# Gathering 8 of every 56 edge columns by one-hot matmuls instead of by indirect DMA, in a graph network kernel

## The chip, the cores and the metric

The kernel runs on 1 core of one Trainium2 chip. The metric is the device time of one execution in microseconds (us). A core has five engines that run side by side, each with its own instruction stream: TensorE (PE; its weight loads are PEld), VectorE (DVE), ScalarE (ACT), GpSimd (POOL) and SyncE (SP). They order each other through semaphores. SP and POOL start the DMA transfers.

## The reference

A node table `x` of 12500 rows by 32 features goes through four layers over the same 200000 edges. Every layer takes h = relu(layernorm(x)), reads h at each edge's source (`src`), makes a message, reduces the messages of each destination (`dst`, sorted) and adds the result to x.

- Layer 0: relu([h[src], h[dst], edge_attr] W1 + b1) W2 + b2, reduced by the maximum per destination.
- Layer 1 (attention): e = leaky(s_src[src] + s_dst[dst]), a softmax of e over the edges of each destination, and the sum of h[src] times its weight.
- Layer 2: an equivariant product of h[src], h[dst] and an edge vector, with weights made per edge by a small network, summed per destination.
- Layer 3: two graph convolutions: `xw = x @ W; msgs = norm[:, None] * xw[row]; out = segment_sum(msgs, col)`, each followed by a relu.

The change concerns the reading of one table row per edge, `h[src]` and `xw[row]`, in layer 1 and in the two convolutions.

## The kernel before

The 200000 edges, padded to 200704, lie as 128 partitions by 1568 columns (`J`). A partition holds 1568 consecutive edges of the sorted list. They are worked through in 28 chunks (`NCH`) of 56 columns (`JC`). Passes are numbered by k: 0 is the edge network, 1 the attention, 2 the equivariant layer, 3 and 4 the two convolutions. The instruction streams are written out by hand, one function per engine; there is no planner, and every wait is a `wait_ge` on a named semaphore. `chunks(eng, body)` writes out chunks 0 and 1 and then loops over the other 26, two chunks per turn (`Fori`), with two buffers b = 0, 1.

How one pass of k = 1, 3, 4 works:

- The node table is stored to DRAM in four groups (`store_table`, line 315), and SP then loads the source indices of a chunk into `idx[:, b]` (`load_idx`, line 339). From chunk 2 on, this load waits for DVE to be done with that buffer (`weighted` in the attention, `scanned` in the convolutions; `body1` line 378, `body3` line 419).
- POOL issues one indirect DMA per column (`gather`, line 463; the instruction is recorded at line 437, in `take`). It fetches 128 table rows, one per partition, 34 words wide in the attention and 32 in the convolutions, into column j of `zin[:, b]`. 56 of them make a chunk.
- DVE waits for all 56 (`gathered{k}_{b}`), then runs segmented scans along the columns, one instruction of 56 elements per feature: 32 in a convolution (`segment_part`, line 1036; its scan is line 1042), 33 in the attention (`body1`, lines 1132 to 1166), where six short instructions, an exponential on ACT (line 612) and a product (line 1158) come before them. The result goes to `zout[:, b]`, which SP stores to DRAM (`later_store`).
- The convolutions read the scan's mask from PSUM (banks 6 and 7), not from SBUF.
- After the last chunk: a carry is passed over the partitions, POOL fetches and mends one row per partition and then fetches the last row of each node with 100 indirect DMAs (`fix_and_fetch`), and DVE updates x.

PE and ACT have almost nothing to do in these passes. At the very start, a histogram of the destinations is made by comparisons on DVE against PSUM (line 964) and matmuls (line 716), beside the first gathers. Pass 0 gathers all 56 columns in its own way (`gather_nodes0`, line 445), and pass 2 interleaves the gather with arithmetic on POOL (`take_rows`, `split_rest`, `split_low`); neither is touched.

## Time and profile before

| | us |
|---|---|
| median of 3 runs | 12687.44 (12684.13 to 12691.82) |
| the profiled execution, its own time | 12693.71 |
| its span, first to last instruction | 12691.9 |

| engine | busy us | share of the span | instructions |
|---|---|---|---|
| PE | 3973.5 | 31% | 21586 |
| DVE | 5000.0 | 39% | 9782 |
| ACT | 3117.6 | 25% | 10327 |
| POOL | 9030.8 | 71% | 9050 |

Busy time counts an engine's own instructions. An issue gap (time in which the engine waits for nothing that the profile shows) is not in it. A timeline row gives the start, the duration, the engine, the source line, the operation with output<-input, the count, and in brackets the idle time before it and what ended it. PEclk is the granted TensorE clock as a share of 2.4 GHz: 0.50 is the lower level of 1.2 GHz.

### The profile page before, as it was taken

Reading aid. Unit: us, or ns where it says so; the run is one execution under the profiler, and the core shown is the slowest. Engines: PE = TensorE matmul, PEld = TensorE weight load, DVE = VectorE, ACT = ScalarE, POOL = GpSimd, SP = SyncE. Lnnn points to the kernel's source line nnn. Section 1 sums busy time; section 2 is a strip of 40 time slices with the busy share of each in tenths; the row PEclk is TensorE's granted clock in tenths of the full one; section 3 lists DMA queues with packets and bytes.
Section 4 is the critical chain, followed back from the end, with each engine's and each line's share of the span. In section 5 each row is a group of like instructions: output and inputs, shape, how many; then the busy total and the mean of one; then the engine's idle time right before and its main releaser. Section 6 shows DMA issues by size and latency. Waiting matters only on the chain.

```text
span 12691.9 us, 88183 instructions
## 1 busy us (share of the span) xinstructions
PE 3973.5 (31%) x21586; PEld 2299.5 (18%) x21586; DVE 5000.0 (39%) x9782; ACT 3117.6 (25%) x10327; POOL 9030.8 (71%) x9050
## 2 busy tenths in 40 slices
PE   2299988000000003666666666500000012000000
PEld 2155544000000002333333333300000001000000
DVE  9533322211111125999999999811010111010101
ACT  0043433000000004777777777600000000000000
POOL 6777776677777777667667667477777776777776
PEclk9966755555555557999999999855555555555555
DMA  3145533011111111111111111011111111111111
GB/s 117 24 57 65 74 52 45 17 27 30 26 29 27 26 33 23 28 29 27 25 29 29 24 29 29 15 24 28 25 28 25 28 21 25 25 28 25 28 25 26
DMA packets 933334, 411.32 MB, mean 32 GB/s; under 512 B 765754, under 2 KB 903751, under 8 KB 932670
## 3 DMA queue, kind: packets, MB, share of 16 engines
q1 hardware_dynamic: 655994, 264.32, 9.7%
q0 software_dynamic: 276928, 142.45, 8.0%
q8 instruction: 145, 2.38, 0.1%
q14 instruction: 267, 2.18, 0.1%
HBM read 236.20 MB, written 169.99 MB: 32 GB/s over the span
## 4 chain that ended last, share of the span: by engine, by line
POOL 53%; issue 23%; DVE 13%; PE 5%; ACT 4%; DMA 1%; DVEq 1%; ACTq 0%; POOLq 0%; SPq 0%
POOL zin L437 35%; POOL ea L437 5%; ACT prod L667 4%; POOL fetched L437 4%; DVE prod L1282 3%; DVE att L1292 3%; PE psum L830 3%; DVE fetched L1292 3%; POOL spread L442 2%; POOL dst_rows L437 2%; POOL att L437 2%; POOL qtemp L437 2%; DVE zout L1042 2%; DVE zin L1067 1%; PE psum L835 1%
## 5 line engine op out<-in xcount | busy, mean ns | idle before, releaser
L437 POOL DMA_INDIRECT zin<-table,idx x6272 | 6091.3, 971 | 2020.6 <-issue 1900.3
L830 PE MATMUL psum<-wz,tz 128*128 128x400 bf16 x6272 | 1487.8, 365 | 1134.2 <-DVE prod L1282 1132.6
L1042 DVE TENSOR_TENSOR_SCAN zout<-psum,carry,zin 128x56 f32<-128x56 f32 (+1 forms) x1792 | 409.3, 310 | 3559.1 <-DMA zin<-table,idx 3559.1
L560 ACT ACTIVATE tz<-psum 128x512 bf16<-128x512 bf16 (+4 forms) x1205 | 856.5, 757 | 2725.7 <-PE psum L853 2121.1
L753 PE MATMUL psum<-ident,carry 128*32 128x128 f32 (+1 forms) x5 | 2.0, 401 | 4152.0 <-DVE carry L1046 4152.0
L667 ACT ACTIVATE prod<-psum,hid 128x48 f32<-128x48 f32 x6272 | 1262.2, 391 | 100.7 <-PE psum L835 80.5
L1282 DVE TENSOR_TENSOR prod<-psum,hid 128x768 f32<-128x768 f32 x1176 | 1081.2, 946 | 229.9 <-ACT hid L677 196.5
L830 PEld LDWEIGHTS psum<-wz,tz 128*128 128x128 bf16 x6272 | 597.4, 104 | 1755.3 <-DVE prod L1282 1264.8
L437 POOL DMA_INDIRECT ea<-table,src_idx x728 | 688.9, 946 | 221.8 <-issue 221.8
L835 PE MATMUL psum<-wz,tz 128*128 128x384 bf16 x3136 | 834.2, 350 | 0.0
L753 PEld LDWEIGHTS psum<-ident,carry 128*32 128x32 f32 (+1 forms) x5 | 0.5, 106 | 4152.8 <-DVE carry L1046 4152.8
L790 PE MATMUL psum<-ident,kcols 128*34 128x128 f32 x1 | 0.4, 398 | 2265.2 <-DVE kcols L1170 2265.2
L1292 DVE TENSOR_REDUCE fetched<-prod 128x96 f32<-128x1536 f32 x392 | 682.3, 1740 | 0.6 <-ACT prod L667 0.6
L1292 DVE TENSOR_REDUCE att<-prod 128x96 f32<-128x1536 f32 x392 | 682.5, 1741 | 0.0
L1146 DVE TENSOR_TENSOR ea<-zin,ea 128x56 f32 (+1 forms) x28 | 7.2, 257 | 1648.2 <-DMA zin<-table,idx 1648.2
L782 PEld LDWEIGHTS psum<-w,hid 64*128 64x128 f32 x3136 | 565.5, 269 | 464.0 <-issue 453.5
L775 PE MATMUL psum<-tz,w 96*64 96x512 f32 x784 | 632.8, 902 | 0.3 <-ACT tz L560 0.3
L437 POOL DMA_INDIRECT fetched<-rows,end_idx x500 | 500.1, 1000 | 157.9 <-issue 150.9
L782 PE MATMUL psum<-w,hid 64*128 64x32 f32 x3136 | 611.0, 349 | 0.0
L532 POOL TENSOR_TENSOR rest<-zin,ea 128x768 f32<-128x768 f32 x196 | 323.7, 1652 | 369.5 <-ACT ea L560 367.0
L612 ACT ACTIVATE psum<-qtemp 128x112 f32<-128x112 f32 x28 | 7.5, 268 | 2097.4 <-DVE qtemp L1151 2097.4
L539 POOL TENSOR_TENSOR ea<-rest,ea 128x768 bf16<-128x768 f32 x196 | 323.8, 1652 | 271.5 <-ACT ea L560 268.8
(242 smaller groups left out, 6679.6 us busy)
## 6 DMA issues: line engine op xcount, KB each, us to landing
rows<-zout SPq DMA_DIRECT2D x112, 896.0 KB, 3.8
zin<-table,idx POOLq DMA_INDIRECT x6272, 2.4
rows<-zout SPq DMA_DIRECT2D x28, 952.0 KB, 3.8
spread<-ea SPq DMA_DIRECT2D x33, 784.0 KB
zin<-in_a SPq DMA_DIRECT2D x28, 896.0 KB, 10.3
zin<-spread SPq DMA_DIRECT2D x28, 896.0 KB, 16.5
dst_rows<-spread SPq DMA_DIRECT2D x28, 896.0 KB
ea<-table,src_idx POOLq DMA_INDIRECT x728
```

Of the source, the lines that this page charges most:

```text
L437: return pool.indirect_dma_start(out=dst, out_offset=None, in_=src, in_offset=bass.IndirectOffsetOnAxis(ap=index, axis=0))
L532: pool.tensor_tensor(rest, zrow(b, ZW)[:, v * V:(v + 1) * V, :].rearrange("p j (s f) -> p (j s) f", s=3), parts[:, (b + v) % 2, :, 0, :], ...
L539: pool.tensor_tensor(parts[:, (b + v) % 2, :, 2, :], rest, parts[:, (b + v) % 2, :, 1, :], ALU.subtract).then_inc(sem("split2"), 1)
L560: return act.activation(dst, src, ACT.Copy)
L667: ins = act.activation(by_hidden[0][:, :, :, k], by_hidden[1][:, :, :, k], ACT.Copy, scale=hid[:, 0, 48 + k:49 + k])
L775: pe.matmul(bank[2 + g % 2][0:64, :], w01[:, :], tz[0:ZW, g % 2, 0:512], start=True, stop=True).then_inc(sem("hidden0"), 1)
L782: ins = pe.matmul(bank[4 + g % 2][:, j * F:(j + 1) * F], hid[0:64, g % 2, j * P:(j + 1) * P], w02[:, :], start=True, stop=True)
L830: ins = pe.matmul(y[:, place[j], 1, 0:NB], rows_[1 + r], wz[q][:, NA + r * NB:NA + (r + 1) * NB], start=(r == 0 and q == 0), stop=(r == 1 ...
L835: ins = pe.matmul(y[:, place[j], 0, 0:NA], rows_[0], wz[q][:, 0:NA], start=(q == 0), stop=(q == 1))
L1042: ins = scan(o[:, :, f], marks[:, cols(c)], src[:, :, f], carry[:, f:f + 1], op0, op1)
L1282: tt(prod[:, j].rearrange("p (a o k) -> p a o k", a=2, k=16), y[:, place[j], :, 0:NA].rearrange("p a (o k) -> p a o k", k=16), hid[:, 0, 1 ...
L1292: dve.tensor_reduce(eo[b][:, G * g + 2 * q:G * g + 2 * q + 2, :].rearrange("p j w -> p (j w)"), prod[:, 2 * q:2 * q + 2].rearrange("p j (o ...
```

## The change

In passes 1, 3 and 4 POOL gathers the first 48 (`POOLED`) columns of each chunk. The last 8 (`PICKS`) are gathered by TensorE from a copy of the table in SBUF:

- A row number s is split once per edge into s = 14 q + r (`prepare_picks`): `high_of` holds q, `low_of` holds r. The table's rows lie so that 7 ways of 128 partitions hold 14 rows each (`load_whole`, one DMA per pass, 7 x 14 x 34 or x 32 words per partition, into `fetched`). It is split into three bf16 parts whose sum is the fp32 value (`split_whole`: two ACT copies and two DVE subtractions, in turn).
- For one column: ACT writes the identity scaled by q (`show_diagonal`). PE multiplies it with ones, so that each partition sees the q of all 128 edges (`show`). DVE compares this with the row's own number for each of the 7 ways and writes a one-hot matrix of 128 x 896 in bf16 (`one_hot`). PE runs 7 x 3 matmuls that accumulate 14 candidate rows per edge in PSUM (`pick`). DVE multiplies them by the one-hot of r and sums over the 14 (`choose`), into the same place of `zin` that the indirect DMA would have filled.
- Diagonals, shown numbers, one-hot matrices and PSUM results have two buffers each. DVE issues the one-hot of column q+1 ahead of the choice for column q.
- DVE's scans of chunk c-1 are cut into parts that stand between the picks of chunk c: three parts of 11 scans in the attention, four parts of 8 in a convolution; those of the last chunk follow its picks.
- SP loads the indices of chunks 0 and 1 before the table is stored, instead of after.

The diff, cut to its core:

```diff
+PICKS = 8
+POOLED = JC - PICKS
+WAYS, LOW = 7, 14
...
+        table_w = {1: AW, 3: F, 4: F}
+        def whole(k):
+            return fetched[:, 0:WAYS * LOW * table_w[k]]
+        def thirds(k):
+            n, lo = WAYS * LOW * table_w[k], JC * AW
+            both = zin[:, 0, lo:lo + n].bitcast(BF16)
+            return [t.rearrange("p (c v) -> p c v", c=WAYS) for t in
+                    (both[:, 0:n], both[:, n:2 * n], zin[:, 1, lo:lo + n // 2].bitcast(BF16))]
+        hot_rows = [dst_rows[:, 448 * q:448 * (q + 1)].bitcast(BF16).rearrange("p (c e) -> p c e", c=WAYS)
+                    for q in range(2)]
+        ones = dst_rows[:, 896:1024]
+        diag = [dst_rows[:, 1024 + P * q:1024 + P * (q + 1)] for q in range(2)]
+        low_hot = [dst_rows[:, 1280 + PICKS * LOW * q:1280 + PICKS * LOW * (q + 1)].rearrange(
+            "p (r v) -> p r v", r=PICKS) for q in range(2)]
+        lines = [hid[:, q, :] for q in range(2)]
+        shown_p = [bank[q][:, 0:P] for q in range(2)]
+        picked_p = [bank[4 + q] for q in range(2)]
...
+            def load_whole(k):
+                sp.wait_ge(sem("table_stored"), 16 * NGR * (k + 1))
+                sp.dma_start(whole(k).rearrange("p (c v) -> p c v", c=WAYS),
+                             table[k][0:P * WAYS * LOW].rearrange("(c m v) w -> m c (v w)", c=WAYS, m=P)
+                             ).then_inc(sem("whole_loaded"), 16)
...
+            for b in range(2):
+                load_idx(1, b, b)
             store_table(1, att[:, :])
+            load_whole(1)
             def body1(i, b, c):
-                hold(sp, sem("weighted"), c - 1)
-                load_idx(1, b, c)
+                if not isinstance(i, int):
+                    hold(sp, sem("weighted"), c - 1)
+                    load_idx(1, b, c)
...
+                sp.wait_ge(sem("scanned"), NCH * k)
+                for b in range(2):
+                    load_idx(k, b, b)
                 store_table(k, h[:, :, :].rearrange("p t f -> p (t f)"))
+                load_whole(k)
                 def body3(i, b, c):
-                    hold(sp, sem("scanned"), NCH * k + c - 1)
-                    load_idx(k, b, c)
+                    if not isinstance(i, int):
+                        hold(sp, sem("scanned"), NCH * k + c - 1)
+                        load_idx(k, b, c)
...
-                    for j in range(JC):
+                    for j in range(POOLED):
...
+            def split_whole(k, n):
+                act.wait_ge(sem("whole_loaded"), 16 * n)
+                hi, mid, lo = thirds(k)
+                t = whole(k).rearrange("p (c v) -> p c v", c=WAYS)
+                copy(hi, t).then_inc(sem("whole_high"), 1)
+                act.wait_ge(sem("whole_rest"), n)
+                copy(mid, t).then_inc(sem("whole_mid"), 1)
+            def show_diagonal(k, q, odd):
+                after(act, sem(f"shown{k}"), q - 1)
+                act.activation(diag[odd], ident[:, :], ACT.Copy,
+                               scale=high_of[:, slice(q, q + 1) if isinstance(q, int) else bass.ds(q, 1)]
+                               ).then_inc(sem(f"diagonal{k}"), 1)
+            def show_chunk(k, c, then=None):
+                for r in range(PICKS):
+                    show_diagonal(k, c * PICKS + r + 1, (r + 1) % 2)
+                    if r == 4 and then:
+                        then()
...
+            split_whole(1, 1)
+            act.wait_ge(sem("picks_ready"), 1)
+            show_diagonal(1, 0, 0)
+            def exponentials(b, c):
                 act.wait_ge(sem("logits"), c + 1)
                 act.activation(weights[b], scales[:, b], ACT.Exp).then_inc(sem("weights_ready"), 1)
+            def body1(i, b, c):
+                show_chunk(1, c, None if isinstance(c, int) and c == 0 else lambda: exponentials(1 - b, c - 1))
             chunks(act, body1)
+            exponentials(1, NCH - 1)
...
+            def show(k, q, odd):
+                pe.wait_ge(sem(f"diagonal{k}"), q + 1)
+                after(pe, sem(f"onehot{k}"), q - 1)
+                pe.matmul(shown_p[odd], ones, diag[odd], start=True, stop=True).then_inc(sem(f"shown{k}"), 1)
+            def pick(k, q, odd):
+                pe.wait_ge(sem(f"onehot{k}"), q + 1)
+                after(pe, sem(f"chosen{k}"), q - 1)
+                n = LOW * table_w[k]
+                for way in range(WAYS):
+                    for third in range(3):
+                        ins = pe.matmul(picked_p[odd][:, 0:n], hot_rows[odd][:, way, :], thirds(k)[third][:, way, :],
+                                        start=(way == 0 and third == 0), stop=(way == WAYS - 1 and third == 2))
+                ins.then_inc(sem(f"picked{k}"), 1)
+            def pick_layer(k, n):
+                pe.wait_ge(sem("whole_split"), n)
+                show(k, 0, 0)
+                def body(i, b, c):
+                    for r in range(PICKS):
+                        show(k, c * PICKS + r + 1, (r + 1) % 2)
+                        pick(k, c * PICKS + r, r % 2)
+                chunks(pe, body)
+            pick_layer(1, 1)
...
+            def prepare_picks(n):
+                s = lines[0][:, 0:NQ].rearrange("p (c r) -> p c r", r=PICKS)
+                t = lines[1][:, 0:NQ]
+                q, r = high_of[:, 0:NQ], low_of
+                link(dve.tensor_copy(s, src_idx[:, :].rearrange("p (c j) -> p c j", j=JC)[:, :, POOLED:]))
...
+                mark(dve.memset(ones, 1.0), "picks_ready", n)
+            def split_whole(k, n):
+                hi, mid, lo = thirds(k)
+                t = whole(k).rearrange("p (c v) -> p c v", c=WAYS)
+                dve.wait_ge(sem("whole_high"), n)
+                mark(tt(t, t, hi, ALU.subtract), "whole_rest", n)
+                dve.wait_ge(sem("whole_mid"), n)
+                mark(tt(lo, t, mid, ALU.subtract), "whole_split", n)
+            def one_hot(k, q, odd):
+                dve.wait_ge(sem(f"shown{k}"), q + 1)
+                after(dve, sem(f"picked{k}"), q - 1)
+                tt(hot_rows[odd], shown_p[odd].unsqueeze(1).broadcast_to([P, WAYS, P]),
+                   part_row[:, :].unsqueeze(2).broadcast_to([P, WAYS, P]), ALU.is_equal
+                   ).then_inc(sem(f"onehot{k}"), 1)
+            def choose(k, b, c, r, w):
+                q, n, odd = c * PICKS + r, LOW * table_w[k], r % 2
+                dve.wait_ge(sem(f"picked{k}"), q + 1)
+                if r == 0:
+                    dve.wait_ge(sem(f"low_hot{k}"), c + 1)
+                line = lines[odd][:, 0:LOW * w].rearrange("p (v w) -> p v w", w=w)
+                tt(line, picked_p[odd][:, 0:n].rearrange("p (v w) -> p v w", v=LOW)[:, :, 0:w],
+                   low_hot[b][:, r, :].unsqueeze(2).broadcast_to([P, LOW, w]), ALU.mult
+                   ).then_inc(sem(f"chosen{k}"), 1)
+                dve.wait_ge(sem(f"chosen{k}"), q + 1)
+                dve.tensor_reduce(zrow(b, table_w[k])[:, POOLED + r, 0:w], line.rearrange("p v w -> p w v"),
+                                  AX.X, ALU.add).then_inc(sem(f"chosen_row{k}"), 1)
+            def pick_layer(k, w, slots, part):
+                one_hot(k, 0, 0)
+                def body(i, b, c):
+                    at = slice(c * PICKS, (c + 1) * PICKS) if isinstance(c, int) else bass.ds(c * PICKS, PICKS)
+                    tt(low_hot[b], iota_f[:, 0:LOW].unsqueeze(1).broadcast_to([P, PICKS, LOW]),
+                       low_of[:, at].unsqueeze(2).broadcast_to([P, PICKS, LOW]), ALU.is_equal
+                       ).then_inc(sem(f"low_hot{k}"), 1)
+                    for r in range(PICKS):
+                        one_hot(k, c * PICKS + r + 1, (r + 1) % 2)
+                        choose(k, b, c, r, w)
+                        if r in slots and not (isinstance(c, int) and c == 0):
+                            part(i if b == 1 else i - 1, 1 - b, c - 1, slots.index(r))
+                chunks(dve, body)
+                for n in range(len(slots)):
+                    part(HALF - 1, 1, NCH - 1, n)
...
+                if part == 0:
+                    dve.wait_ge(sem(f"gathered1_{b}"), 16 * POOLED * (i + 1))
+                    dve.wait_ge(sem("chosen_row1"), PICKS * (c + 1))
...
+                if part >= 2:
+                    if part == 2:
+                        dve.wait_ge(sem("weighted"), c + 1)
+                    ins = scan_features(o, decay, o, 11 * (part - 2), 11 * (part - 1), ALU.mult, ALU.add)
+                    if part == 4:
+                        end_chunk(1, c, ins, o, F + 1)
+            pick_layer(1, F + 1, (1, 4, 5, 6, 7), attend)
...
             def convolve(k):
+                if k == 3:
+                    prepare_picks(2)
+                else:
+                    mark(dve.memset(ones, 1.0), "picks_ready", 3)
+                split_whole(k, k - 1)
                 link(dve.memset(carry[:, :], 0.0))
-                def body(i, b, c):
-                    dve.wait_ge(sem(f"gathered{k}_{b}"), 16 * JC * (i + 1))
-                    if not isinstance(i, int):
-                        dve.wait_ge(sem(f"stored{b}"), 16 * (HALF * k + i))
-                    segment_scan(k, F, b, c, mask, ALU.mult, ALU.add, zrow(b, F))
-                chunks(dve, body)
+                def summed(i, b, c, part):
+                    if part == 0:
+                        dve.wait_ge(sem(f"gathered{k}_{b}"), 16 * POOLED * (i + 1))
+                        dve.wait_ge(sem(f"chosen_row{k}"), PICKS * (c + 1))
+                        if not isinstance(i, int):
+                            dve.wait_ge(sem(f"stored{b}"), 16 * (HALF * k + i))
+                    ins = scan_features(orow(b, F), mask[:, cols(c)], zrow(b, F), 8 * part, 8 * part + 8,
+                                        ALU.mult, ALU.add)
+                    if part == 3:
+                        end_chunk(k, c, ins, orow(b, F), F)
+                pick_layer(k, F, (2, 3, 4, 5), summed)
```

## Rows read from the trace of the kernel before

**Rows 1.** The page's shares of the chain of work that ended last.
```profile
POOL 53%; issue 23%; DVE 13%; PE 5%; ACT 4%; DMA 1%; DVEq 1%; ACTq 0%; POOLq 0%; SPq 0%
```

**Rows 2.** Timeline, pass 3: gathers at a turn of the loop, and the scans.
```profile
8790.27 0.94 POOL L437 DMA_INDIRECT zin<-table,idx  x1 [0.30 <-issue]
8791.52 0.94 POOL L437 DMA_INDIRECT zin<-table,idx  x1 [0.30 <-issue]
8792.85 7.31 DVE L1042 TENSOR_TENSOR_SCAN zout<-psum,carry,zin 128x56 f32<-128x56 f32 x32 [62.27 <-DMA zin<-table,idx]
8794.44 0.94 POOL L437 DMA_INDIRECT zin<-table,idx  x1 [1.97 <-issue]
```

**Rows 3.** Windows of the gathers of passes 1, 3, 4: PE, PEld, DVE, ACT, POOL busy (count).
```profile
2516.40:4498.20 1981.80, 0.00 (x0) 0.00 (x0) 310.47 (x1164) 7.22 (x27) 1481.72 (x1568) 0.50 0.16 28
8368.60:10347.70 1979.10, 0.00 (x0) 0.00 (x0) 202.75 (x891) 0.00 (x0) 1479.33 (x1568) 0.50 0.12 26
10557.50:12536.10 1978.60, 0.00 (x0) 0.00 (x0) 202.75 (x891) 0.00 (x0) 1479.35 (x1568) 0.50 0.12 26
```

**Rows 4.** Timeline, start of pass 4: last table store, index loads, first gather.
```profile
10554.45 0.32 SPq L323 DMA_DIRECT2D table<-prod  x1
10554.82 0.92 SPq L340 DMA_DIRECT2D idx<-in_src  x2
10557.51 0.94 POOL L437 DMA_INDIRECT zin<-table,idx  x1 [64.13 <-DMA idx<-in_src]
```

**Rows 5.** DMA issues: KB each, median us from issue to landing.
```profile
zin<-in_a SPq DMA_DIRECT2D x1, 2352.0 KB, 10.1
table<-prod SPq DMA_DIRECT2D x3, 192.0 KB, 1.9
```

**Rows 6.** Timeline, pass 2: bf16 matmuls at either clock.
```profile
5149.91 0.85 PE L830 MATMUL psum<-wz,tz 128*128 128x400 bf16 x4 [2.42 <-DVE prod L1282]
5150.92 0.84 PE L830 MATMUL psum<-wz,tz 128*128 128x400 bf16 x4
5159.66 1.54 PE L830 MATMUL psum<-wz,tz 128*128 128x400 bf16 x4
5160.99 0.85 PE L835 MATMUL psum<-wz,tz 128*128 128x384 bf16 x2
```

**Rows 7.** Windows: layer 0, layer 2; before DMA share and GB/s stands PEclk.
```profile
951.00:1268.00 317.00, 317.00 (x1123) 183.44 (x1122) 98.63 (x386) 124.83 (x242) 239.60 (x255) 0.62 0.50 65
5100.00:7900.00 2800.00, 1834.81 (x11892) 1029.46 (x11892) 2621.57 (x3557) 2069.41 (x7616) 1939.98 (x1653) 0.92 0.14 27
```

**Rows 8.** Groups by line: busy us, mean ns.
```profile
L1282 DVE TENSOR_TENSOR prod<-psum,hid 128x768 f32<-128x768 f32 x1176 | 1081.2, 946 | 229.9 <-ACT hid L677 196.5 <-PE psum L835 18.1 <-DVE carry L1046 7.5
L964 DVE TENSOR_TENSOR fetched<-psum,ea 128x1400 bf16<-128x1400 f32 x112 | 178.8, 1597 | 0.0
L1245 DVE TENSOR_TENSOR qtemp<-att,ea 128x448 f32<-128x448 f32 x42 | 23.6, 617 | 0.0
L1292 DVE TENSOR_REDUCE att<-prod 128x96 f32<-128x1536 f32 x392 | 682.5, 1741 | 0.0
L560 ACT ACTIVATE ea<-zin 128x1536 bf16<-128x1536 f32 x196 | 290.9, 1484 | 208.1 <-DVE zin L1276 208.1
L775 PE MATMUL psum<-tz,w 96*64 96x512 f32 x784 | 632.8, 902 | 0.3 <-ACT tz L560 0.3
```

**Rows 9.** Timeline, start of pass 1: a long DVE instruction beside a gather.
```profile
2520.53 3.48 DVE L1128 TENSOR_TENSOR_SCAN ea<-pen,fix,ea 128x1568 f32<-128x1568 bf16 x1 [120.88 <-DMA ea<-spread]
2521.45 3.32 POOL L437 DMA_INDIRECT zin<-table,idx  x1 [0.30 <-issue]
```

**Rows 10.** Timeline, early: an all-SBUF DVE instruction.
```profile
59.99 1.79 DVE L942 TENSOR_TENSOR ea<-ea 128x1568 f32<-128x1568 f32 x1
```

**Rows 11.** Window 100 to 317 us; then gathers within it (ns min/median/max).
```profile
100.00:317.00 217.00, 84.94 (x882) 71.19 (x882) 217.00 (x127) 0.00 (x0) 163.99 (x174) 1.00 0.18 50
L437 POOL DMA_INDIRECT qtemp<-table,src_idx x56: 940/944/947, 131.5 to 200.1; - x56
```

More of the change, by code:

```diff
@@ L690, in _ @@
             root(3)
+            split_whole(3, 2)
+            act.wait_ge(sem("picks_ready"), 2)
+            show_diagonal(3, 0, 0)
+            chunks(act, lambda i, b, c: show_chunk(3, c))
             for s in range(NT // G + 1):
@@ L703, in _ @@
                                    bias=b31[:, 0:1]).then_inc(sem("relu3"), 1)
+            split_whole(4, 3)
+            act.wait_ge(sem("picks_ready"), 3)
+            show_diagonal(4, 0, 0)
+            chunks(act, lambda i, b, c: show_chunk(4, c))
         @block.tensor
@@ L841, in _ @@
             show_mask(keep, 2)
+            pick_layer(3, 2)
             turn_carry(3)
@@ L1085, in before_chunk @@
                     body(i - 1, 1, c - 1)
+            for way in range(WAYS):
+                link(ts(part_row[:, way:way + 1], dump[:, :], float(way * P - EP), None, ALU.add))
             fix_index()
@@ new lines, in scan_features, with end_chunk @@
+            def scan_features(o, marks, src, lo, hi, op0, op1):
+                for f in range(lo, hi):
+                    ins = scan(o[:, :, f], marks, src[:, :, f], carry[:, f:f + 1], op0, op1)
+                return ins
+            def end_chunk(k, c, ins, o, w):
+                ins.then_inc(sem("scan_steps"), 1)
+                dve.wait_ge(sem("scan_steps"), NCH * k + c + 1)
+                dve.tensor_copy(carry[:, 0:w], o[:, JC - 1, 0:w]).then_inc(sem("scanned"), 1)
+                dve.wait_ge(sem("scanned"), NCH * k + c + 1)
@@ L1126, in _ @@
+            prepare_picks(1)
+            split_whole(1, 1)
             dve.wait_ge(sem("spread1_loaded"), 16)
@@ L1130, in _, with attend @@
             link(dve.memset(peak[:, 0:1], -BIG))
-            def body1(i, b, c):
+            def attend(i, b, c, part):
                 z, o, logit = zrow(b, AW), orow(b, RW), ea[:, 0, cols(c)]
@@ L1160, in body1 @@
-                dve.wait_ge(sem("weighted"), c + 1)
-                for f in range(F + 1):
-                    ins = scan(o[:, :, f], decay, o[:, :, f], carry[:, f:f + 1], ALU.mult, ALU.add)
-                ins.then_inc(sem("scan_steps"), 1)
-                dve.wait_ge(sem("scan_steps"), NCH + c + 1)
-                dve.tensor_copy(carry[:, 0:F + 1], o[:, JC - 1, 0:F + 1]).then_inc(sem("scanned"), 1)
-                dve.wait_ge(sem("scanned"), NCH + c + 1)
-            chunks(dve, body1)
+                if part == 0:
+                    dve.wait_ge(sem(f"gathered1_{b}"), 16 * POOLED * (i + 1))
+                    dve.wait_ge(sem("chosen_row1"), PICKS * (c + 1))
+                    step(tt(logit, z[:, :, F], ea[:, 2, cols(c)], ALU.add), 1)
+                    step(stt(logit, logit, LEAKY, logit, ALU.mult, ALU.max), 2)
+                    step(scan(after_, pen[:, cols(c)], logit, first, ALU.add, ALU.max), 3)
+                    tt(weight, logit, after_, ALU.subtract)
+                    step(tt(decay, before_, after_, ALU.subtract), 4)
+                    tt(decay, decay, pen[:, cols(c)], ALU.add).then_inc(sem("logits"), 1)
@@ new lines, in attend @@
+                weight, decay = weights[b][:, 0], weights[b][:, 1]
+                if part == 1:
+                    if not isinstance(i, int):
+                        dve.wait_ge(sem(f"stored{b}"), 16 * (HALF * 1 + i))
+                    dve.wait_ge(sem("weights_ready"), c + 1)
+                    ts(o[:, :, F], weight, 1.0, None, ALU.mult)
+                    ts(o[:, :, F + 1], after_, 1.0, None, ALU.mult)
+                    tt(o[:, :, 0:F], z[:, :, 0:F], weight.unsqueeze(2).broadcast_to([P, JC, F]), ALU.mult
+                       ).then_inc(sem("weighted"), 1)
```

35 lines of the change are left out of this document (19 added, 16 removed).

## The prediction

> **What bounds the kernel now.** I read the page's chain of waits first: 53% of what ended last is POOL's own work and 23% its issue gaps [rows 1]. Then the timeline of one convolution: POOL starts a gather every 1.248 us (0.944 busy, 0.304 between), with one longer gap of 1.97 at each turn of the two-chunk loop, while DVE waits 62 us for a chunk's last DMA and scans it in 7.31 us [rows 2]. Then the windows of the three passes that change: 1981.8, 1979.1 and 1978.6 us, together 5939.5, with 1568 gathers each, PE idle and DVE busy for 310, 203 and 203 us [rows 3]. The check: 1568 x 1.248 + 13 turns x 1.67 = 1978.6. So these passes last as long as POOL needs to issue one DMA per column, whatever it fetches: the 34-word rows of the attention cost what the 32-word rows cost. A chunk is 1979/28 = 70.7 us.
>
> **What the change removes.** 8 x 28 x 3 = 672 gathers from the engine that sets the end: 672 x 1.248 = 838.7 us. A chunk falls to 48 x 1.248 + 0.8 = 60.7 us. The loop's own gap stays. Besides, the indices of chunks 0 and 1 are loaded ahead of the table. In pass 4 the first gather stood 3.06 us behind the issue of the last table store, waiting for the indices [rows 4]; the table's last group lands in 1.9 us [rows 5], so POOL can start some 0.8 us sooner, and likewise in pass 3: 1.5 us gained in all. In pass 1 other work of POOL hides both.
>
> **What it adds, and what hides it.** 8 picks must fit into 60.7 us of POOL, or 7.6 us each. None of these instructions is in the trace as such; these are the nearest rows.
>
> PE, per pick: 21 bf16 matmuls of 448 columns (476 in the attention), and one fp32 matmul of 128 columns. At the full clock four of 400 and two of 384 columns took 5150.92 - 5149.91 = 1.01 us for 2368 columns [rows 6], so 9408 columns take 4.0 and 9996 take 4.3. At half clock four of 400 took 1.33 us [rows 6], so 7.8 and 8.3. The fp32 one: 512 columns are two records of 902 ns mean [rows 8], a quarter of that is 0.45. Together 4.5 (4.8 in the attention), or 8.3 (8.8) at half clock.
>
> DVE, per pick: the one-hot, 896 elements from PSUM, at 946 ns for 768 and 1597 for 1400 [rows 8], is 1.08; the product, 448 elements, 0.62 [rows 8]; the reduction, 448 elements at 1741 ns for 1536 [rows 8], 0.5 to 0.65, and up to twice that if its stride costs. With 0.3 for the wait on its own result: 2.6. The scans are the same as before, 7.31 us per chunk, cut up. Where a part of 8 scans (1.83) or 11 (2.5) stands in a slot, DVE needs 4.4 to 5.1 us for that slot, about PE's 4.5 to 4.8.
>
> These two run side by side, as the buffers are double and the one-hot of column q+1 is issued before the choice for q: while PE picks q+1, DVE chooses q, scans and makes the one-hot of q+2. So a pick takes the larger of the two, 4.5 to 5.1 us, and 8 take 36 to 41. What waits behind DVE's wait for the 48 gathers are the other picks, the store of the result and SP's index load for chunk c+2; that load needs part 3 or the attention's product, three to four picks or 15 to 20 us later, and POOL wants it 60.7 later. ACT writes one small diagonal per pick. The cover left is some 20 us per chunk, and that is why I count the picks at nothing. Were it gone, each microsecond of a pick beyond 7.6 would cost 8 x 84 = 672 us.
>
> At the start of a pass POOL runs two chunks, 121 us, without waiting for DVE. The table copy (1.6 MB; 2352 KB landed in 10.1 us [rows 5]) takes 7 to 10 us, two ACT copies of 3136 elements at 1484 ns for 1536 [rows 8] 3.0 each, two all-SBUF subtractions at 1.79 us for 1568 [rows 10] 3.6 each: the first pick starts about 22 us in. Chunk 0 is released in the 14th pick, at 22 + 14 x 5 = 92 us. No stall, with 29 us to spare; at 8.3 us a pick it would be 138, a stall of 17 per pass. At the end of a pass the last picks are done before the last gather lands (they follow the gathers of chunk 26 by 35 us of 60.7), and then the same scans follow: nothing, up to 1 us per pass for the cuts.
>
> What POOL pays for DVE: one gather beside a 3.48 us scan with all inputs in SBUF took 3.32 us instead of 0.94, 2.4 more [rows 9]. The six subtractions of 3.6 us are such instructions: 2.4 each is 14 us, from 0 to 6 x 3.6 = 22. The smaller ones are the twelve of `prepare_picks` (224 elements, twice) and one comparison of 112 elements per chunk, some 0.26 us. The attention had several short all-SBUF instructions per chunk, and its gathers were busy 1481.7 us against 1479.3 in pass 3 [rows 3]: the 2.4 is the one stretched gather. So I take 1 us for all of them; bounds 0 and 84 x 0.26 + 6 = 28. The three instructions per pick read at most one input from SBUF. In the window from 100 to 317 us DVE was busy all the time with the histogram's comparisons, which have the one-hot's form, and 56 gathers took 940 to 947 ns [rows 11]: 0. The Trainium skill (GPSIMD Engine Reference, 1. Specifications) says that GpSimd shares its SBUF interfaces with VectorE and contends with instructions that have two SBUF inputs or run in a two-port mode. By it the picks' instructions cost nothing and the 84 comparisons may cost, which would make the sum 22 us more; the attention's gathers above speak against that.
>
> **The sum**, against the profiled execution's own 12693.7 (span 12691.9 and 1.8 around it): - 838.7 - 1.5 + 14 + 1 + 1 = 11869.5. The runs' median, 12687.4, is 6.3 lower, so the prediction is 11863.
>
> **The clock.** In the three passes, with PE idle, the granted clock is 0.50 [rows 3]. In layer 2, bf16 matmuls with waits of 1 to 2.5 us between them had 0.92; in layer 0, fp32 matmuls kept PE busy for 317 of 317 us and had 0.62 [rows 7]. The picks are of layer 2's kind, with about 20 us of rest in each chunk; I allow one or two picks at half clock after it, 4 to 8 us more out of the 20. At layer 0's 0.62 a pick's 9408 columns take 4.0/0.62 = 6.5, with the rest 7.0: 56 us, still under 60.7, and the attention's 7.5 just so. The Trainium skill (TensorE: Matmul & The Clock Gate, Part 1) says that the slow state is the default and sustained activity releases it. By this the picks have the full clock and 11863 stands; layer 0's row disagrees, and leaves the second rival below its chance.
>
> **The rivals.**
> 1. Part of the cover is used up: picks take 6 to 8 us through semaphore hops and slow clocks. For: every pick has four hand-overs among ACT, PE and DVE. Against: double buffers. Steady chunks still hide, the start of each pass does not: 3 x 15 to 20 us, 11920.
> 2. TensorE becomes the bound: the clock stays at 0.50 and the hand-overs show. This is the one on the other side. It acts in all 84 chunks, and makes the kernel slower from 8.84 us per pick on (70.7/8). With 8.3 and 8.8 from the rows and 1 us of exposed hand-overs a pick takes 9.3 and 9.8: passes of 28 x 74.4 + 22 = 2105 (twice) and 28 x 78.4 + 22 = 2217, 6427 in all against 5939, which gives 12687 + 488 = 13175. With the hand-overs hidden it would be 1881 twice and 1993, 12500. Against it: layer 2's 0.92.
> 3. DVE's new instructions stretch gathers after all. 672 picks at 0.4 us (a sixth of the stretch in rows 9) are 270: 12130. Against it: the gathers of 940 to 947 ns [rows 11].
> 4. The change doesn't do what it says, that is, POOL's pace is set by something that fewer gathers don't relieve: 12690. Against it: the pitch is constant over 1568 gathers.
>
> **How the numbers follow.** Forecast 0.76, rival 1 0.10, rival 2 0.05 (0.03 of it slower), rival 3 0.07, rival 4 0.02. The forecast's own range is 11845 (no stretches) to 11905 (all bounds at their upper end). Rival 1 carries it to 11960, and a little of rival 3 lies inside; below 11845 hardly anything can come, 11840. A measurement of this kernel tells about 0.2%, 25 us, from no change. Faster: 0.76 + 0.10 + 0.07 + 0.02 = 0.95, from which I take 0.01 for what I have not thought of; within 0.2%: 0.02; slower: 0.04.
>
> **What would show it.** In the changed profile the windows of the three gathers should be about 1699 us each, with 1344 gathers at a pitch of 1.248; POOL's waits should name no index DMA beyond the pass starts; DVE should wait on gathers once per chunk, for about 20 us; PE should be busy for some 60% of these windows, and PEclk well over 0.50. A gather pitch above 1.26 means rival 3, POOL waiting for `idx` at chunk 2 rival 1, at each chunk rival 2. The prediction is wrong if DVE never waits for gathers there.

## The result: 11802 us, 61 us below the forecast

The changed kernel takes 11802.29 us (median of 4 runs, 11789.16 to 11808.45), the kernel before beside it 12689.24 (4 runs). The ratio is 0.930, with a 95% interval of 0.9284 to 0.9316. The direction and the bulk of the gain are as forecast, but 11863 is 61 us too long, and the range ended at 11840, 38 us above the result. The profiled execution took 11808.45 us (span 11806.6).

The changed kernel's page, share of the span and number of instructions by engine, and the clock that TensorE was granted in 40 slices:

```profile
PE 7106.5 (60%) x37048; PEld 3946.3 (33%) x37048; DVE 6746.2 (57%) x11923; ACT 3396.5 (29%) x11008; POOL 8419.4 (71%) x8378
...
PEclk9976665568888856999999999987888875888886
...
POOL 52%; issue 22%; DVE 14%; PE 5%; ACT 5%; DMA 1%; DVEq 1%; ACTq 0%; POOLq 0%; SPq 0%
```

TensorE went from 31% to 60% of the span and VectorE from 39% to 57%, and the chain that ended last is still POOL's, with its issue gaps, as in [rows 1]. The windows of the three passes, in the columns of [rows 3]:

```profile
2521.40:4201.60 1680.20, 1077.54 (x5150) 538.00 (x5150) 890.51 (x1865) 95.05 (x249) 1271.01 (x1344) 0.84 0.17 31
8075.60:9759.30 1683.70, 1012.46 (x5154) 544.26 (x5154) 782.37 (x1601) 95.83 (x227) 1274.46 (x1344) 0.80 0.13 29
9968.40:11651.80 1683.40, 1011.02 (x5154) 543.62 (x5154) 780.92 (x1595) 95.81 (x227) 1274.21 (x1344) 0.80 0.13 29
```

5047.3 us against 5939.5: the passes give 892 us; the profiled executions differ by 885, since the rest gives 7 back. 1344 gathers at 1.248 are 1677.3, so a pass is its gathers and 3 to 6 us. The prediction had 22 us more in each, for 13 long gaps. They are gone. This is the changed kernel in pass 3 where chunk 12 begins (chunks are counted from 0). The last gather of chunk 11 starts at 8799.40, its landing releases VectorE's scan at 8801.93, and the second gather of chunk 12 follows at the usual 0.30. It is the place to set beside [rows 2], where chunk 6 begins and POOL is idle for 1.97 us ahead of the second gather:

```profile
8799.40 0.94 POOL L482 DMA_INDIRECT zin<-table,idx  x1 [0.30 <-issue]
8800.65 0.94 POOL L482 DMA_INDIRECT zin<-table,idx  x1 [0.30 <-issue]
8801.90 0.94 POOL L482 DMA_INDIRECT zin<-table,idx  x1 [0.30 <-issue]
8801.93 1.91 DVE L1317 TENSOR_TENSOR_SCAN zout<-psum,carry,zin 128x56 f32<-128x56 f32 x8 [22.47 <-DMA zin<-table,idx]
8803.15 0.94 POOL L482 DMA_INDIRECT zin<-table,idx  x1 [0.30 <-issue]
```

39 gaps less account for 66 us: in the kernel before, the starts of the gathers at these 39 places lay 22.4, 22.0 and 21.6 us in all beyond the usual 1.248. The search for their cause fills most of the experiments.

### The profile page after: what moved, and what is told of

It reads as the page before. It is cut to its first block, busy times and chain, and to the rows that moved or that the text cites. A ratio compares the mean times of both kernels' runs of the same rounds, so it can differ in the third digit from the quotient of the medians.

```text
span 11806.6 us, 125772 instructions
## 1 busy us (share of the span) xinstructions
PE 7106.5 (60%) x37048; PEld 3946.3 (33%) x37048; DVE 6746.2 (57%) x11923; ACT 3396.5 (29%) x11008; POOL 8419.4 (71%) x8378
## 3 DMA queue, kind: packets, MB, share of 16 engines
q1 hardware_dynamic: 658730, 269.24, 10.5%
q14 instruction: 259, 2.12, 0.1%
## 4 chain that ended last, share of the span: by engine, by line
POOL 52%; issue 22%; DVE 14%; PE 5%; ACT 5%; DMA 1%; DVEq 1%; ACTq 0%; POOLq 0%; SPq 0%
POOL zin L482 32%; POOL ea L482 6%; ACT prod L744 4%; POOL fetched L482 4%; DVE prod L1486 3%; DVE fetched L1496 3%; PE psum L944 3%; DVE att L1496 3%; POOL spread L487 2%; POOL dst_rows L482 2%; POOL att L482 2%; POOL qtemp L482 2%; DVE zout L1158 2%; DVE zin L1183 1%; PE psum L949 1%
## 5 line engine op out<-in xcount | busy, mean ns | idle before, releaser
L482 POOL DMA_INDIRECT zin<-table,idx x5600 | 5471.0, 977 | 1746.5 <-issue 1634.5
L887 PE MATMUL psum<-zin,dst_rows 128*128 128x448 bf16 (+1 forms) x14112 | 3011.8, 371 | 1905.4 <-DVE dst_rows L1278 1902.2
L887 PEld LDWEIGHTS psum<-zin,dst_rows 128*128 128x128 bf16 x14112 | 1400.5, 101 | 3313.1 <-DVE dst_rows L1278 1943.4
L638 ACT ACTIVATE dst_rows<-ident,rest 128x128 f32<-128x128 f32 x675 | 270.3, 401 | 4128.3 <-PE psum L878 4128.2
L1289 DVE TENSOR_TENSOR hid<-psum,dst_rows 128x448 f32<-128x448 f32 (+1 forms) x672 | 419.9, 625 | 716.4 <-PE psum L887 716.4
L1278 DVE TENSOR_TENSOR dst_rows<-psum,part_row 128x896 bf16<-128x896 f32 x675 | 726.7, 1077 | 13.5 <-DVE carry L1324 11.8
L1496 DVE TENSOR_REDUCE fetched<-prod 128x96 f32<-128x1536 f32 x392 | 682.4, 1741 | 1.0 <-ACT prod L744 1.0
L1496 DVE TENSOR_REDUCE att<-prod 128x96 f32<-128x1536 f32 x392 | 682.5, 1741 | 0.0
L1293 DVE TENSOR_REDUCE zin<-hid 128x32 f32<-128x448 f32 (+1 forms) x672 | 634.5, 944 | 23.1
```

The lines of the kernel that those rows point to most:

```text
L482: return pool.indirect_dma_start(out=dst, out_offset=None, in_=src, in_offset=bass.IndirectOffsetOnAxis(ap=index, axis=0))
L887: ins = pe.matmul(picked_p[odd][:, 0:n], hot_rows[odd][:, way, :], thirds(k)[third][:, way, :], start=(way == 0 and third == 0), stop=(way ...
L1278: tt(hot_rows[odd], shown_p[odd].unsqueeze(1).broadcast_to([P, WAYS, P]), part_row[:, :].unsqueeze(2).broadcast_to([P, WAYS, P]), ALU.is_equal
L1293: dve.tensor_reduce(zrow(b, table_w[k])[:, POOLED + r, 0:w], line.rearrange("p v w -> p w v"), AX.X, ALU.add).then_inc(sem(f"chosen_row{k} ...
L1496: dve.tensor_reduce(eo[b][:, G * g + 2 * q:G * g + 2 * q + 2, :].rearrange("p j w -> p (j w)"), prod[:, 2 * q:2 * q + 2].rearrange("p j (o ...
```

## Experiments

**Do the picks or the number of gathers take the gaps away, and what do the picks cost?** The first runs the kernel before with 48 gathers per chunk and nothing in place of the other 8.

```diff
-                    for j in range(JC):
+                    for j in range(48):
...
-                dve.wait_ge(sem(f"gathered1_{b}"), 16 * JC * (i + 1))
+                dve.wait_ge(sem(f"gathered1_{b}"), 16 * 48 * (i + 1))
```

> The kernel before, with POOL gathering only the first 48 columns of each chunk in passes 1, 3 and 4 and nothing in the place of the other 8 (they keep what lies in the buffer, and the output is not the reference's). Theory A (the loop's body of 2 x 48 gathers is short enough that its turn costs no pause, whatever the other engines do): no gather starts more than 1.4 us after the one before it except beside a long DVE instruction, passes of about 1677 us, time 12689 - 839 - 65 = 11785. Theory B (the pause vanished because PE, DVE and ACT now work beside POOL, or because of the earlier index loads): the 13 gaps of 2.9 us stay in each pass, passes of 1699, time 11850. Against the changed kernel's 11802 it also prices the picks: by theory A they cost 17 us, the stretches of gathers by the six subtractions; by theory B the picks would have gained 48.

Measured: 11794.9 us, ratio 0.9294 (0.9279 to 0.931). Its window of pass 3:

```profile
8063.60:9740.90 1677.30, 0.00 (x0) 0.00 (x0) 202.54 (x891) 0.00 (x0) 1267.98 (x1344) 0.50 0.13 28
```

Two things follow. With PE idle and no other change the gaps go too, so it is the number of gathers and not the picks. And the 672 picks with all that belongs to them cost 7 us by the medians, which the two intervals do not tell from nothing. The windows are finer: 1680.2, 1683.7 and 1683.4 us with the picks against 1679.7, 1677.3 and 1677.2 without, 13 us in all. So the picks themselves stay hidden behind the gathers (the prediction's cover holds); what the 13 us are is said below under the stretches.

The second pads the changed kernel's loop with 48 semaphore increments per turn, in case the length of the loop's body made the gap; the third takes 52 gathers; the fourth writes the loop out, so that there is no turn at all.

> The changed kernel with 48 semaphore increments more on POOL in each turn of its gather loops (24 ahead of column 24 of either chunk), none in the written-out chunks. Theory A in the form that the number of instructions in the loop's body decides: the gap of 2.9 us at each turn comes back, 39 x 1.67 = 65 us beside what the increments themselves take (39 x 48 x 0.03 to 0.1, 56 to 190 us): 11920 to 12060, with the gaps seen at the first gather of a turn. Theory B: no gap at the turns, only those at the increments: 11860 to 11990.

> The kernel before with 52 gathers per chunk and nothing in the place of the other 4 (output not the reference's). Theory A: the gaps of 2.9 us are either all there (the limit lies between 96 and 104 gathers per turn; passes of 1839 us, time 12270) or all gone (it lies between 104 and 112; passes of 1817, time 12205); a shortening in proportion would be a third answer. Theory B: all there, 12270.

```diff
-                for b in range(2):
-                    body(0, b, b)
-                with pool.Fori(1, HALF) as i:
+                for i in range(HALF):
                     for b in range(2):
                         body(i, b, 2 * i + b)
```

> The kernel before with POOL's gather loops of passes 1, 3 and 4 written out, 28 chunks one after the other with no loop; all 56 columns are gathered. Theory A in the form that the branch back to the head of a long body costs the pause: no gaps, passes of 1957 us, time 12689 - 65 = 12624. If instead the pause belongs to the fetching of any long stretch of instructions, written-out code has it too, or more of it: 12689 or above. Theory B: unchanged gaps in the same places, 12689.

Measured: the padded one 11802.83 us, no gap. That is below both ranges that were expected: the 1872 increments took no time that shows, and no run here shows the 0.03 to 0.1 us that each was priced at. 52 gathers: 12209.44, passes of 1819.7, 1817.1 and 1817.2 us, no gap (1456 x 1.248 = 1817.1). Written out: 12696.75, ratio 1.0001 (0.9992 to 1.0011), and the gaps stand where they stood. Its timeline in pass 3 where an odd chunk ends, and then where the next even one ends:

```profile
8484.66 0.94 POOL L437 DMA_INDIRECT zin<-table,idx  x1 [0.30 <-issue]
8485.91 0.94 POOL L437 DMA_INDIRECT zin<-table,idx  x1 [0.30 <-issue]
8487.16 5.06 DVE L1040 TENSOR_TENSOR_SCAN zout<-psum,carry,zin 128x56 f32<-128x56 bf16 x22 [62.60 <-DMA zin<-table,idx]
8488.87 0.94 POOL L437 DMA_INDIRECT zin<-table,idx  x1 [2.02 <-issue]
...
8557.60 0.94 POOL L437 DMA_INDIRECT zin<-table,idx  x1 [0.30 <-issue]
8558.85 0.95 POOL L437 DMA_INDIRECT zin<-table,idx  x1 [0.30 <-issue]
8558.95 4.16 DVE L1040 TENSOR_TENSOR_SCAN zout<-psum,carry,zin 128x56 f32<-128x56 f32 x18 [64.12 <-DMA zin<-table,idx]
8560.10 0.94 POOL L437 DMA_INDIRECT zin<-table,idx  x1 [0.30 <-issue]
```

So the gap is no "loop's own gap": there is no loop here. It comes after the first gather of chunks 2, 4 and so on to 26, 2.02 us instead of 0.30, and never at an odd chunk. The scan at 8487.16 marks when the odd chunk's last gather had landed; POOL goes on 1.71 us later (1.59 in [rows 2]).

**Whose gap is it: the indices', the wait's, the destination's?** Three kernels, each run once. One reads the indices of these passes from the table of all indices that is resident anyway, with the loops written out as above. One, written out too, also drops the loads per chunk, and POOL waits for the scan itself. One takes the columns in reverse.

```diff
-                        take(zrow(b, row_width)[:, j, 0:w], table[k], idx[:, b, j:j + 1]
+                        take(zrow(b, row_width)[:, j, 0:w], table[k], src_idx[:, c * JC + j:c * JC + j + 1]
...
-                    hold(pool, sem(f"idx_loaded{b}"), 16 * (HALF * (k - 1) + i + 1))
+                    hold(pool, sem("scanned"), NCH * k + c - 1)
...
-                    for j in range(JC):
+                    for j in reversed(range(JC)):
```

> The kernel before with the gathers of the attention pass and of the two convolutions written out (as in e4) and their indices read from the resident table of all indices instead of the two buffers that are filled per chunk; loads of the two buffers and the waits on them stay. Theory A, the pause of about 1.7 us after every 112th gather belongs to the place of the indices (two buffers of 56 columns, read in turn): the pauses go and the passes take 3 x 22 us less, 12690 - 66 = 12624. Theory B, it belongs to the wait on the index load, or to the destination: the pauses stay, 12695.

> As e7, and the index loads per chunk are left out in these passes; GpSimd waits for the scan of the chunk two back itself, instead of for the index load that had waited for it. Theory A (place of the indices): as e7, no pauses, about 12624. Theory B1 (wait on the index load, or that load beside the gathers): here the pauses go though e7 has them. Theory B2 (destination or the semaphores of the gathers): pauses here too, 12695.

> The kernel before with the 56 gathers of a chunk in the order of columns 55 to 0 in the attention pass and the two convolutions. Theory E, the pause belongs to the destination (the second gather of an even chunk waits at the first columns, or after the last ones of the other buffer): it moves or goes, 12624 us if it goes. Theory F, it belongs to the sequence (number of gathers between waits, or their semaphores): unchanged, 12690.

Measured: 12684.83, 12664.18 and 12692.78 us, all three with 13 gaps per pass of the same size at the same places; passes of 1978 to 1982 us. Neither the place of the indices nor their load, nor what POOL waits for ahead of a chunk, nor the order of the columns makes the gap. (The second is 20 us shorter outside of these passes: between the last gather of layer 0 and the first of its repair POOL stood idle for 53 to 82 us in different executions. That is why kernels that were run once are judged by their passes and not by their totals.)

**The count, and the semaphore.** 54 and 55 gathers per chunk; then all 56, with the last 8 counting up a second semaphore; then, as the control for that one's second wait, one semaphore and VectorE waiting twice for the same value (its second wait adds no new condition).

```diff
                         take(zrow(b, row_width)[:, j, 0:w], table[k], idx[:, b, j:j + 1]
-                             ).then_inc(sem(f"gathered{k}_{b}"), 16)
+                             ).then_inc(sem(f"gathered{k}_{b}" if j < 48 else f"late{k}_{b}"), 16)
...
-                    dve.wait_ge(sem(f"gathered{k}_{b}"), 16 * JC * (i + 1))
+                    dve.wait_ge(sem(f"gathered{k}_{b}"), 16 * 48 * (i + 1))
+                    dve.wait_ge(sem(f"late{k}_{b}"), 16 * (JC - 48) * (i + 1))
```

> The kernel before with 54 gathers per chunk in the attention pass and the two convolutions (the last two columns keep old contents, VectorE waits for 54). Length of a pass without pauses 28 x 54 x 1.2485 = 1888 us, with 13 pauses of 1.7 us 1910 us. Theory C, the pause comes only at exactly 56 per chunk (the last columns or the count 112): none here. Theory D, it sets in between 104 and 112 gathers per turn, so here (108) it may stand: 13 pauses.

> The kernel before with 55 gathers per chunk in the three passes (the last column keeps old contents, VectorE waits for 55). 28 x 55 x 1.2485 = 1922.7 us per pass without pauses, 1945 with 13 of them. Theory G1, 56 in a row on one semaphore are needed: none. Theory G2, the bound lies between 54 and 55: pauses, perhaps shorter ones.

> The kernel before, and the last 8 gathers of each chunk count up a second semaphore, for which VectorE waits too. Theory G, the pause belongs to the semaphore of the gathers (its 56 increments of 16 per chunk; the gather after the pause was ready when the last gather of the chunk before had landed): it goes here, as it goes with 48 and 52 gathers, 12624 us. Theory F, it belongs to the number of gathers per turn: unchanged, 12690.

> The kernel before, in which VectorE waits twice for the same count of the gathers' one semaphore. Theory G, the gathers' semaphore makes the pause: 13 pauses per pass as before, 12687 us. Theory H, the second wait of VectorE was what took them away in e12: no pauses, 12621.

> The kernel of e12 again, timed. The pauses are worth 22.4 + 22.0 + 21.6 = 66 us by the three passes of the kernel before, so 12687 - 66 = 12621 us, ratio 0.9948. If the one look of e12 (12598, 89 less) was more than run to run spread in the rest of the kernel, it is 12598 again. If the pauses come back or their time is lost elsewhere, 12687.

Measured: with 54 (12403.91 us) and 55 (12515.63) there is no gap, with passes of 1887 to 1889 and 1922 to 1924 us. With the second semaphore all 56 gathers of a chunk are issued and there is none either: 12598.08 in a single run, and over six runs 12606.32, ratio 0.9943 (0.993 to 0.9956). The control keeps its 13 gaps per pass (12657.95 us, most of the difference again behind layer 0). The timeline of pass 3 with the second semaphore, where the third chunk begins:

```profile
8461.71 0.94 POOL L437 DMA_INDIRECT zin<-table,idx  x1 [0.30 <-issue]
8462.96 0.94 POOL L437 DMA_INDIRECT zin<-table,idx  x1 [0.30 <-issue]
8463.00 3.26 DVE L1042 TENSOR_TENSOR_SCAN zout<-psum,carry,zin 128x56 f32<-128x56 bf16 x14 [62.45 <-DMA zin<-table,idx]
8464.20 0.94 POOL L437 DMA_INDIRECT zin<-table,idx  x1 [0.30 <-issue]
```

The control's timeline at the same place:

```profile
8472.46 0.94 POOL L437 DMA_INDIRECT zin<-table,idx  x1 [0.30 <-issue]
8473.70 3.48 DVE L1042 TENSOR_TENSOR_SCAN zout<-psum,carry,zin 128x56 f32<-128x56 bf16 x15 [62.27 <-DMA zin<-table,idx]
8475.38 0.94 POOL L437 DMA_INDIRECT zin<-table,idx  x1 [1.98 <-issue]
```

And the windows of the three passes with the second semaphore, in the columns of [rows 3]:

```profile
2497.40:4456.80 1959.40, 0.00 (x0) 0.00 (x0) 309.75 (x1164) 7.22 (x27) 1481.80 (x1568) 0.50 0.17 28
8321.90:10278.80 1956.90, 0.00 (x0) 0.00 (x0) 202.36 (x891) 0.00 (x0) 1479.30 (x1568) 0.50 0.13 26
10489.60:12446.60 1957.00, 0.00 (x0) 0.00 (x0) 202.61 (x891) 0.00 (x0) 1479.39 (x1568) 0.50 0.13 26
```

The sum is 5873.3 us against 5939.5 in [rows 3], 66.2 less at the same number of gathers and the same busy time. So what the runs show is this: in these passes the gap comes only with all 56 gathers of a chunk counted by one semaphore (55 do not make it, and 48 + 8 on two do not), and it is worth 66 us. The interval of the timed ratio, 56 to 89 us, holds that. Other ways to divide the 56 were not tried. The end of the gap follows the landing of the odd chunk's last gather, on which VectorE's scan starts: in pass 3 of the kernel before the next gather comes 1.59 us after the scan's start at 11 of the 13 gaps (1.71 and 1.56 at the other two), while the gaps themselves differ from 1.91 to 2.12 us. Why POOL should wait for that landing is not shown. Open too is why it comes at every second chunk alone, and why layer 0's 56 gathers per chunk, with one semaphore for each of six buffers, have no gap.

**How far does the cover reach?** The changed kernel with 10, 11 and 12 picks per chunk instead of 8 (in the one with 11 the double buffers alternate by `b * PICKS + r`, since 11 is odd). These also serve as a search for a better version.

```diff
-PICKS = 8
+PICKS = 12
...
-                whole_part = lines[1][:, NQ:2 * NQ].bitcast(I32)
+                whole_part = dst_rows[:, 0:NQ].bitcast(I32)
```

> The changed kernel with 10 picks and 46 gathers in each chunk instead of 8 and 48. In the changed kernel a chunk of a pass takes 60.1 us, all of it gathers, and VectorE waits 23 us of it for them. If the gathers still set the pace (main theory): 168 more gathers go, 168 x 1.248 = 209.7 us, so 11802 - 210 = 11592 us, VectorE's wait for the gathers falls to about 23.2 - 2 x 4.2 - 2 x 1.25 = 12.3 us per chunk. Rival, the cover is nearly used up: VectorE or TensorE becomes the bound of a chunk, POOL waits, and the gain is under 150 us (above 11650).

> 11 picks and 45 gathers in each chunk. Main theory, gathers still set the pace: 252 gathers fewer than the changed kernel, 252 x 1.248 = 314.5, so 11488 us, and VectorE's wait per chunk falls to about 23.2 - 3 x 5.45 = 6.9 us. Rival: the first pick after a wait runs at the 1.2 GHz level (6.7 us instead of 4.1) and the wait on the gathers is gone only in part, so that this one lands no lower than 11592.

> The changed kernel with 12 picks and 44 gathers in each chunk. With 10 and 11 picks the saving per gather was kept whole (11581 and 11486 us; VectorE still waited for gathers). Gathers 44 x 1.248 = 54.9 us per chunk; VectorE's and TensorE's work per chunk 12 x 4.15 to 4.5 + scan, masks and carry of some 10 us with the conflicts (in the changed kernel 60.1 - 23.2 = 36.9 us beside 8 picks, so about 36.9 + 4 x 4.2 = 53.7). Theory A, the gathers still set the pace: 84 gathers fewer than with 11, 11486 - 105 = 11381 us. Theory B, the cover is used up at 12: about 56 to 60 us per chunk, 11450 to 11700 us.

Measured: 11581.32 us, ratio 0.9129 (0.9109 to 0.9149); 11485.64, 0.9057 (0.9038 to 0.9077); 11402.84, 0.8986 (0.8964 to 0.9008). From 8 to 10 the gain is 221 us for 210 expected, from 10 to 11 it is 96 for 105, from 11 to 12 only 83, which lies between the two forecasts (11381, and 11450 or more). By the windows of the three passes the gains are 210, 104 and 80 us. VectorE's wait for the gathers in pass 3 fell from 22.9 us per chunk to 12.3 and 6.8, as expected. The windows with 12 picks of pass 1 and of pass 3:

```profile
2520.00:4087.20 1567.20, 1500.52 (x7671) 777.71 (x7672) 1181.45 (x2193) 142.22 (x361) 1165.22 (x1232) 1.00 0.18 32
7970.20:9513.50 1543.30, 1444.26 (x7730) 797.00 (x7730) 1069.42 (x1938) 140.78 (x339) 1168.15 (x1232) 0.98 0.15 31
```

And from its waits (total, times, longest), VectorE's on the gathers in pass 3, POOL's on an index load in pass 1:

```profile
DVE zout L1317 <- DMA zin<-table,idx: 48.0, 19, 3.6
...
POOL zin L482 <- DMA idx<-in_src: 33.9, 24, 1.7
```

1232 gathers are 1537.5 us: pass 3 still ends with its gathers, with 48 us of VectorE's wait left of 596.5, and TensorE busy for 94% of it. In pass 1, where a pick has 476 columns, TensorE is busy for 96%, VectorE no longer waits for the gathers at all, POOL for the first time waits for a chunk to be released, and the pass is 30 us longer than its gathers. The cover ends here: at 11 picks in all passes, at 12 in the convolutions. A thirteenth was not tried. 12 picks is the fastest of the kernels run, 10.1% below the kernel before.

## Why the prediction was right, and where it was wrong

**The step that failed** is the sentence "The loop's own gap stays", with its 13 turns x 1.67 per pass. The reading of the rows was right (13 gaps, 1.67 each, one per two chunks), the cause was a guess from a coincidence: the gaps come once per turn of the loop, and so does everything else that has the period of two buffers. The row itself names no cause, it says only "issue". The gap has nothing to do with the turn (it stands with the loop written out) but with 56 gathers on one semaphore, which 48 no longer are. This term is 66 us too long, and the others, 5 us too short together, make it 61. It also made the range too narrow on its lower side: "below 11845 hardly anything can come" priced every known stretch at zero and left this gap's 66 us whole, though no row showed the origin of this term.

The trace of the kernel before already spoke against the turn. Layer 2's pass, which also counts the 56 gathers of a chunk by one semaphore for each of two buffers, has 13 gaps of this kind, somewhat shorter, at the same places, after the first gather of chunks 2, 4 and so on to 26 (1.22 us, the first 0.88). But POOL gathers one chunk ahead there, so a turn of its loop starts with an odd chunk, and an even one begins in the middle of a turn. First the start of chunk 3, at the head of a turn, then that of chunk 4:

```profile
5114.61 0.96 POOL L437 DMA_INDIRECT zin<-table,idx  x1
5115.88 0.94 POOL L437 DMA_INDIRECT zin<-table,idx  x1 [0.31 <-issue]
...
5231.54 0.97 POOL L437 DMA_INDIRECT zin<-table,idx  x1
5233.73 0.94 POOL L437 DMA_INDIRECT zin<-table,idx  x1 [1.22 <-issue]
```

These gaps stay in every run, the changed kernel included, as no run touched this pass.

**672 gathers at 1.248**, 838.7 us: right. The pitch did not move (1344 gathers and 1677.3 us in the run without picks). Rivals 3 and 4 are out.

**The stretches**, 14 us: the mechanism was right, the size a little low, 18 us. The subtractions stretch the gather beside them as foretold. Two of pass 3:

```profile
8085.31 3.42 DVE L1270 TENSOR_TENSOR fetched<-fetched,zin 128x3136 f32<-128x3136 f32 x1 [7.70 <-ACT zin L605]
8085.84 3.71 POOL L482 DMA_INDIRECT zin<-table,idx  x1 [0.30 <-issue]
8089.86 0.94 POOL L482 DMA_INDIRECT zin<-table,idx  x1 [0.30 <-issue]
...
8091.69 3.43 DVE L1272 TENSOR_TENSOR zin<-fetched,zin 128x3136 bf16<-128x3136 f32 x1 [2.95 <-ACT zin L605]
8092.36 3.57 POOL L482 DMA_INDIRECT zin<-table,idx  x1 [0.30 <-issue]
```

Each costs 2.6 to 3.0, not the 2.4 of [rows 9]. In pass 1 they fall on the scatters ahead of the pass and cost 6.6 us there (133.25 us instead of 126.64), a place that the prediction had not named. The small all-SBUF instructions cost next to nothing: pass 3 is 6.4 us longer than in the run without picks, 5.4 of it these two. The Trainium skill (GPSIMD Engine Reference, 1. Specifications) says that a VectorE instruction with two SBUF inputs contends with GpSimd. The gathers beside the 3.4 us instructions agree; the 28 comparisons of 0.26 us in each pass are left with 0.5 (pass 1, 1680.2 against 1679.7) to 1 us, where 28 x 0.26 would be 7.

**The picks.** The bounds held. The timeline of pass 3 after VectorE's wait for a chunk's gathers, first VectorE's rows, then TensorE's of the same stretch:

```profile
8743.88 1.06 DVE L1278 TENSOR_TENSOR dst_rows<-psum,part_row 128x896 bf16<-128x896 f32 x1
8744.86 0.61 DVE L1289 TENSOR_TENSOR hid<-psum,dst_rows 128x448 f32<-128x448 f32 x1
8745.51 0.91 DVE L1293 TENSOR_REDUCE zin<-hid 128x32 f32<-128x448 f32 x1
...
8745.00 6.73 PE L887 MATMUL psum<-zin,dst_rows 128*128 128x448 bf16 x21 [23.34 <-DVE dst_rows L1278]
8751.56 0.38 PE L878 MATMUL psum<-dst_rows 128*128 128x128 f32 x2
8751.78 4.14 PE L887 MATMUL psum<-zin,dst_rows 128*128 128x448 bf16 x21
```

21 matmuls in 4.14 us where 4.0 was worked out from [rows 6]; the diagonal's matmul 0.38 for 0.45; the one-hot 1.06 for 1.08; the product 0.61 for 0.62; the reduction 0.91, the upper case ("up to twice that if its stride costs"), as it did. VectorE's sum is 2.6 all the same, since no wait on its own result shows. In this pass VectorE waited 22.9 us per chunk for gathers (596.5 in 26 waits), in the attention 18.5 (500.7 in 27), where "some 20" was said. TensorE was busy for 60 to 64% of the windows, where 60% was said.

**The start of a pass.** In pass 1 the index load for chunk 2 is issued 97 us after the first gather (87 and 86 in passes 3 and 4); 92 was worked out, and 121 would have been in time. In passes 3 and 4 the first gather came 0.7 and 2.0 us sooner after what it waits for (9.8 and 62.1 us of wait instead of 10.5 and 64.1), 2.7 for 1.5.

**The clock.** 0.80 and 0.84 in the three windows, where "well over 0.50" was asked, and one pick per chunk slower, as allowed. The first one after 23 us of rest took 6.73 us, the next 4.14. With 12 picks and almost no rest the windows have 0.98 and 1.00. Rival 2, with the clock at 0.50, is out. Layer 0 had 0.62 at 317 busy of 317 us [rows 7]; being busy all the time does not by itself keep the clock down, for here 94% busy goes with 0.98. What does in layer 0 is not shown. The Trainium skill (TensorE: Matmul & The Clock Gate, Part 1) has the slow state as the default that sustained activity releases. The windows of this change agree with that; layer 0's 0.62 is still a row against it.

**Rival 1** (passes' starts exposed) did not occur, with 8 picks or with more. What begins at 12 picks in pass 1 is a wait of POOL for `idx` at nearly every chunk, which the prediction gave as rival 2's sign: TensorE becomes the bound, at a clock of 1.00 and not at 0.50.

## What to carry to other kernels

Before a constant gap is carried over into a changed kernel, ask what it counts: here the same period fitted the loop's turn, the two buffers and the gathers per semaphore, and only removing each in turn told them apart. A term of the sum whose cause no row shows belongs into the range with both ends, kept and gone.

Work for an idle TensorE that takes instructions from the engine at the bound is worth their whole pitch as long as VectorE still waits for that engine once per chunk. In pass 3 that wait (22.9 us per chunk with 8 picks, under 4 with 12) told how many more would fit.

When a long run of indirect DMAs per buffer counts up one semaphore, look for an idle time after it and try a second semaphore: edits in three places gave 0.4 to 0.7% here without any other change. That it helps elsewhere is not shown.

## What the runs showed of the hardware that I had not expected

- 56 consecutive gathers on one semaphore, with two buffers in turn, cost 1.5 to 1.8 us per two chunks in passes 1, 3 and 4; 55 do not, and 48 + 8 on two semaphores do not (5939.5 and 5873.3 us for the same 4704 gathers). Layer 0, with six buffers, has no such gap.
- TensorE's granted clock was 1.00 over 1567 us of bf16 matmuls with 96% busy (each pick has one small fp32 one besides), against 0.62 for layer 0's fp32 ones with 100% [rows 7].
- A reduction of 448 elements to 32 took 0.90 to 0.94 us, nearly twice what the 1536-element one of [rows 8] costs per element (1741 ns / 1536 x 448 = 0.51).
